# A product-key feed-forward layer: gathered rows weighed later, and split anew over ScalarE, VectorE and TensorE

## The chip, the cores and the metric

The kernel runs on one core of one Trainium2 chip. The metric is the device time of one execution in microseconds; lower is better. TensorE multiplies matrices, VectorE (DVE) and ScalarE (ACT) work on tiles in the on-chip memories, GpSimd (POOL) issues the indirect gathers, and SyncE (SP) issues the other transfers.

## The reference, cut to what matters

A tokenizer, an attention-like mixing layer and a product-key feed-forward layer stand one after the other over 64 x 132 tokens of 64 channels. The change touches the last one alone. For each token and each of 8 heads it picks 16 of 4096 table rows and sums them by their softmax weights; the sums of the key and the value table then serve as k and v of a causal attention.

```python
def _L0_ffn_ref(x, Wq_pk, pk_keys, Wq, keys_table, values_table, Wo):
    ...
        final_scores, pk_idx = jax.lax.top_k(score, FINAL_TOPK)
        final_indices = jnp.take_along_axis(index, pk_idx, axis=-1)
        final_scores = jax.nn.softmax(final_scores, axis=-1)
    ...
    k = jnp.einsum('bnhk,bnhkd->bnhd', kv_scores, keys_table[ind])
    v = jnp.einsum('bnhk,bnhkd->bnhd', kv_scores, values_table[ind])
    sim = jnp.einsum('bihd,bjhd->bhij', q, k)
    ...
    out = jnp.einsum('bhij,bjhd->bhid', attn, v)
```

## The kernel before, in words

`front` prepares the tokens, `main` does the feed-forward layer, `final` applies the last projection. `main` walks through 22 blocks of 384 tokens (3 tiles of 128), two per pass of a hardware loop. Every engine runs its own program, written out slot by slot: a block has 160 slots, and semaphores alone tie the engines together. An engine works strictly in the order written, so whatever stands behind a waiting instruction waits too.

Five of the eight heads are dense: in each of 32 slots TensorE makes the scores of 128 table rows (L948), masks those not chosen with `drop` (L952), and multiplies the table by the probabilities of two slots before (L923); ScalarE takes the exponential in between (`wt`, L1080). VectorE makes a mask `drop` for four slots at a time (L1294).

Three heads are gathered. VectorE's `list_rows` finds the 16 row numbers of each token (`row_of`, L1256) and their weights (`share`). GpSimd's `gather` (L809) waits for `row_of` and for a free buffer (`weighed`), and issues 16 indirect transfers per tile, one per chosen row, into `rows[t]`, [128 tokens, 16, 128]. Nine such tiles (three heads of three) make a block. `WEIGH` has for each of them the slot w in which its weighing begins:

- ScalarE (`scale_rows`, L1050) waits for the rows to land and scales the first four into `part[t]`, two in slot w+1 and two in slot w+2;
- VectorE (`weigh`, L1279) adds four more onto these in its slot w, and eight more in slot w+1, each with one `scalar_tensor_tensor`;
- TensorE (`turn_rows`, L918) transposes and sums the four partial sums in slot w+8, and ScalarE copies the result to `kvg_s` in slot w+9.

Beside all this runs `select`, which finds the chosen rows of the next heads in phases of 20 slots (`selecting` starts them 57 slots ahead), with its ranks (`rank`, L1205, which TensorE picks up at L848), and `attend`, the attention of the previous heads, also in phases of 20 slots; its VectorE step at L1313 (`oT`) waits for ScalarE's `inv_sums` (L1042), which is made in slot 19 of the phase. In each slot VectorE does `mask`, `attend`, `select`, `weigh`, in this order.

```python
for slot in range(SLOTS):
    ...
    attend(i, q * HEADS + slot // PHASE, slot % PHASE)
    select(i, *selecting(q, slot))
    for y in range(2):
        if slot - y in WEIGH:
            w = WEIGH.index(slot - y)
            weigh(i, q * NG + w // 3, w % 3, y)
```

Of the kernel before, what the change touches and what calls it, by code (L numbers as in the profile page):

```python
# [13 lines left out]
BLK, TILES = 384, 3  # L14
# [15 lines left out]
PHASES = (("d", 0), ("g", 0), ("d", 1), ("g", 1), ("d", 2), ("d", 3), ("g", 2), ("d", 4))  # L30
ATTENDS = (("d", 3, 1), ("g", 2, 1), ("d", 4, 1), ("d", 0, 0), ("d", 1, 0), ("g", 0, 0), ("d", 2, 0), ("g", 1, 0))
LEAD = 57
WEIGH = (6, 23, 39, 54, 71, 86, 108, 123, 136)
COMMON = (("top", 6), ("cut", 6), ("top2", 6), ("cand", 1), ("idx2", 1), ("best", 3))
AFTER = (("cand1", 3), ("best2", 3), ("cand2", 3), ("picked", 1))
STAGES = {"d": COMMON + AFTER + (("place", 1), ("key", 1), ("near", 3), ("shift", 1), ("near8", 3), ("near4", 1), ("near2", 1)),
# [456 lines left out]
def main(nc, ctx, sb, sem, bank, env):  # L493
# [11 lines left out]
    with ExitStack() as local:  # L505
        def sb(name, shape, dt=f32):
# [52 lines left out]
        row_of = [sb(f"row_of{j}", [128, TILES, TOP], u32) for j in range(3)]  # L559
        share = [sb(f"share{j}", [128, TILES, TOP]) for j in range(3)]  # L560
        rows = [sb(f"rows{t}", [128, TOP, 2 * C]) for t in range(TILES)]
        part = [sb(f"part{t}", [128, 4, 2 * C]) for t in range(TILES)]
        kvg_s = sb("kvg_s", [2 * C, BLK])

        kT = sb("kT", [128, ATT])
# [16 lines left out]
        names = ["scores", "probs", "dropped", "mixed", "kv_sb",  # L582
                 "sims", "sims_sb", "below", "top_exp", "total", "ln", "shifted",
                 "hi", "lo", "turned", "split_sb", "rank", "ranks_ps", "ranks_sb",
                 "far", "cell_exp", "rows_known", "scaled", "weighed", "turned_rows", "kvg_sb",
                 "q_ps", "q_sb", "v_ps", "v_sb", "negmax", "att_exp", "ln_sums", "inv_sums", "pt0", "pt0_sb",
                 "pt1", "pt1_sb", "pv", "o_sb", "step", "summed", "negmax2"]
        s = {n: sem("m_" + n) for n in names}
# [213 lines left out]
        @block.gpsimd  # L802
        def _(pool):
            def gather(i, b, x):
                hold(pool, s["rows_known"], i * (2 * NG) + (b * NG + x + 1), passed["pool"])
                for t in range(TILES):
                    hold(pool, s["weighed"], i * (6 * NG) + (3 * (b * NG + x) + t + 1), passed["pool"])
                    for r in range(TOP):
                        pool.indirect_dma_start(rows[t][:, r, :], None, tabg[x],  # L809
                                                bass.IndirectOffsetOnAxis(ap=row_of[x][:, t, r:r + 1], axis=0)).then_inc(d_rows[t], 16)  # L810

            with pool.Fori(0, NBLK // 2) as i:
                for q in range(2):
                    for x in range(NG):
                        gather(i, q, x)
# [3 lines left out]
        def _(pe):  # L819
# [89 lines left out]
            def turn_rows(i, q, slot, g, t):  # L909

                b, k, sub = selecting(q, slot)
                pe.wait_ge(s["weighed"], i * (6 * NG) + (3 * g + t + 4))
                pe.wait_ge(s["sims_sb"], i * (2 * HEADS) + (b * HEADS + k + 1 + (sub >= 14)))
                past = turned_until(b, k) - (sub < 3 and PHASES[k - 1][0] == "d")
                pe.wait_ge(s["ranks_sb" if sub in (3, 4) else "split_sb"], dense(i, past))
                hold(pe, s["kvg_sb"], i * (6 * NG) + (3 * g + t + 1), passed["pe"])
                for y in range(4):
                    last = nc.tensor.matmul(Gb, part[t][:, y, :], ident[:], start=(y == 0), stop=(y == 3))  # L918
                last.then_inc(s["turned_rows"], 1)

            def mix(c, p):
# [52 lines left out]
        def _(act):  # L974
# [69 lines left out]
            def scale_rows(i, g, t, half):  # L1044

                if half == 0:
                    act.wait_ge(d_rows[t], i * (512 * NG) + 256 * (g + 1))
                    act.wait_ge(s["turned_rows"], i * (6 * NG) + (3 * g + t + 1))
                for y in (2 * half, 2 * half + 1):
                    last = nc.scalar.activation(part[t][:, y, :], rows[t][:, y, :], ACT.Copy, scale=share[g % NG][:, t, y:y + 1])  # L1050
                if half == 1:
                    last.then_inc(s["scaled"], 1)

            def keep_rows(i, g, t):

# [12 lines left out]
            act.sem_inc(s["pt0_sb"], 1)  # L1068
            act.sem_inc(s["kv_sb"], 1)
            act.sem_inc(s["kvg_sb"], 1)  # L1070
            copy_scores(0, 0, 0)
            for slot in range(-LEAD, 0):
                select(0, *selecting(0, slot))
            with act.Fori(0, NBLK // 2) as i:
                for q in range(2):
                    for slot in range(SLOTS):
                        d, c = slot // CHUNKS, slot % CHUNKS
                        e = q * ND + d
                        act.wait_ge(s["scores"], scored(i, e, c))
                        nc.scalar.activation(wt[c % 4][:], score_b[c % 3][:, 0:BLK], ACT.Exp).then_inc(s["probs"], 1)  # L1080
                        if c == AHEAD:
                            keep_kv(i, e)
                        select(i, *selecting(q, slot))
                        attend(i, q * HEADS + slot // PHASE, slot % PHASE)
                        for y in range(2):
                            if slot - 1 - y in WEIGH:
                                w = WEIGH.index(slot - 1 - y)
                                scale_rows(i, q * NG + w // 3, w % 3, y)
                        if slot - 9 in WEIGH:
                            w = WEIGH.index(slot - 9)  # L1090
                            keep_rows(i, q * NG + w // 3, w % 3)
# [7 lines left out]
        def _(dve):  # L1099
# [171 lines left out]
            def weigh(i, g, t, half):  # L1271
                j = g % NG
                if half == 0:
                    dve.wait_ge(s["scaled"], i * (6 * NG) + (3 * g + t + 1))
                for r in ((4,), (8, 12))[half]:
                    for y in range(4):
                        if r > 4 and y % 2 == 0:
                            dve.wait_ge(s["summed"], 8 * (3 * g + t) + r - 8 + y + 2)
                        last = nc.vector.scalar_tensor_tensor(out=part[t][:, y, :], in0=rows[t][:, r + y, :], scalar=share[j][:, t, r + y:r + y + 1],  # L1279
                                                              in1=part[t][:, y, :], op0=ALU.mult, op1=ALU.add)  # L1280
                        if r < 12:
                            last.then_inc(s["summed"], 1)
                if half == 1:
                    last.then_inc(s["weighed"], 1)

# [11 lines left out]
            def attend(i, m, sub):  # L1297
# [9 lines left out]
                if sub == 7:  # L1307
                    dve.wait_ge(s["negmax2"], n + 1)
                    nc.vector.tensor_tensor(negmax[:, :, 1], negmax[:, :, 1], negmax[:, :, 2], ALU.min).then_inc(s["negmax"], 1)  # L1309
                if sub == 16:  # L1310
                    dve.wait_ge(s["inv_sums"], n + 1)
                    dve.wait_ge(d_o, i * (32 * HEADS) + 16 * (m + 1))
                    nc.vector.tensor_tensor(oT[:], Ck[0:C, 0:ATT], inv_sums[:], ALU.mult).then_inc(s["o_sb"], 1)  # L1313
# [17 lines left out]
            with dve.Fori(0, NBLK // 2) as i:  # L1331
                for q in range(2):
                    for slot in range(SLOTS):
# [2 lines left out]
                        if c % GROUP == 0:  # L1336
                            mask(i, e + (c // GROUP + 2) // GROUPS, (c // GROUP + 2) % GROUPS)
                        attend(i, q * HEADS + slot // PHASE, slot % PHASE)
                        select(i, *selecting(q, slot))
                        for y in range(2):  # L1340
                            if slot - y in WEIGH:
                                w = WEIGH.index(slot - y)
                                weigh(i, q * NG + w // 3, w % 3, y)

                dve.drain()
                dve.wait_ge(s["step"], step(2, 2, "near4"))
                dve.wait_ge(s["summed"], 48 * NG)
                dve.sem_clear(s["step"])
                dve.sem_clear(s["summed"])
                dve.sem_inc(s["step"], step(0, 2, "near4"))  # L1350
# [133 lines left out]
```

## Time and profile before

| | before |
|---|---|
| median of 3 runs | 6018.2 us (6013.81 to 6024.13) |
| profiled execution | 6009.31 us, span 6007.6 us |
| mean granted TensorE clock | 0.914 of full |
| busy: PE / PEld | 5134.1 (85%) / 3392.4 (56%) us |
| busy: DVE / ACT / POOL | 4739.9 (79%) / 3069.8 (51%) / 4018.8 (67%) us |

The span runs from the first to the last instruction of one execution; the few microseconds around it are the rest of its time. Busy shares are averages over the front part (until 465 us), the 22 blocks and the last projection. Views name an engine, a line of the kernel and the tiles written and read (`rows<-tabg,row_of`); an idle time has behind it what ended it. PE is TensorE's multiplying, PEld its loading of weights, which overlaps.

### The profile page before, as it was taken

How to read it: one execution, taken by the hardware profiler on the slowest of the kernel's cores; microseconds unless marked ns; L12 is line 12 of the kernel's file. 1: busy time of each engine (PE TensorE's matmuls, PEld its weight loads, DVE VectorE, ACT ScalarE, POOL GpSimd, SP SyncE). 2: the span in 40 equal slices, each digit the busy share in tenths (PEclk: the TensorE clock that was granted, in tenths of full speed). 3: DMA queues.
4: the chain of work that ended last, by engine and by line, in shares of the span. 5: the costliest groups of instructions: out<-in, count | busy, mean ns of one | idle time of the engine just before them, and what ended most of it. 6: DMA issues, size and time to landing. Idle time of an engine off the chain costs nothing. (4 is left out here: it accounts for less than half of the span.)

```text
span 6007.6 us, 112456 instructions
## 1 busy us (share of the span) xinstructions
PE 5134.1 (85%) x27121; PEld 3392.4 (56%) x27121; DVE 4739.9 (79%) x22539; ACT 3069.8 (51%) x7946; POOL 4018.8 (67%) x3206
## 2 busy tenths in 40 slices
PE   5547888898988988988899888898988889988978
PEld 3434555555555655555555555565555555555547
DVE  4568888888878987888788888887888878888860
ACT  2324555555555655555555555555555555555540
POOL 0007787787877877878778777787787877877830
PEclk7558999999999999999999999999999999999985
DMA  3015655555655656555555565555555655556534
GB/s 85 16 46 139 156 151 143 159 151 145 158 137 151 162 142 159 154 150 151 144 151 153 147 162 143 152 158 146 145 154 147 160 137 154 154 139 164 150 105 146
DMA packets 525578, 850.97 MB, mean 142 GB/s; under 512 B 218349, under 2 KB 400305, under 8 KB 510705
## 3 DMA queue, kind: packets, MB, share of 16 engines
q1 hardware_dynamic: 423537, 635.61, 39.8%
q0 software_dynamic: 101376, 207.82, 13.0%
q8 instruction: 255, 4.18, 0.3%
q14 instruction: 410, 3.36, 0.2%
HBM read 726.37 MB, written 79.00 MB: 134 GB/s over the span
## 5 line engine op out<-in xcount | busy, mean ns | idle before, releaser
L809 POOL DMA_INDIRECT rows<-tabg,row_of x3168 | 4005.5, 1264 | 1746.4 <-issue 1398.4
L923 PE MATMUL bank<-wt,tbl 128*128 128x384 f32 x7044 | 2938.3, 500 | 263.2 <-ACT wt L1080 262.3
L1080 ACT ACTIVATE wt<-bank 128x384 f32<-128x384 f32 x3520 | 1721.4, 490 | 1701.0 <-PE bank L952 1626.2
L923 PEld LDWEIGHTS bank<-wt,tbl 128*128 128x128 f32 x7044 | 1271.4, 195 | 527.2 <-ACT wt L1080 292.5
L948 PE MATMUL bank<-pairs,sel_score 128*128 128x384 f16 x3520 | 1171.0, 333 | 28.1 <-issue 22.4
L952 PE MATMUL bank<-drop,out 128*128 128x384 f16 x3520 | 1166.4, 331 | 5.6 <-DVE drop L1294 5.6
L1294 DVE TENSOR_TENSOR drop<-rep 128x1536 f16<-128x1536 f16 x882 | 831.9, 943 | 42.1 <-issue 30.8
L1279 DVE SCALAR_TENSOR_TENSOR part<-rows,share,part 128x128 f32<-128x128 f32 x2376 | 653.7, 340 | 50.1 <-ACT part L1050 49.3
L952 PEld LDWEIGHTS bank<-drop,out 128*128 128x128 f16 x3520 | 351.3, 100 | 491.9 <-issue 470.2
L948 PEld LDWEIGHTS bank<-pairs,sel_score 128*128 128x128 f16 x3520 | 362.2, 103 | 317.9 <-issue 58.9
L1313 DVE TENSOR_TENSOR oT<-bank,inv_sums 64x396 f32<-64x396 f32 x179 | 100.5, 561 | 557.5 <-ACT inv_sums L1042 554.2
L1050 ACT ACTIVATE part<-rows,share 128x128 f32<-128x128 f32 x792 | 272.9, 396 | 440.4 <-DMA rows<-tabg,row_of 440.1
L1183 DVE TENSOR_TENSOR near<-key_of,key 128x2048 uint16<-128x2048 uint16 x336 | 399.1, 1213 | 0.0
L1029 ACT ACTIVATE prob<-bank,negmax 66x66 f32<-66x66 f32 (+1 forms) x1074 | 307.3, 344 | 154.3 <-DVE negmax L1309 153.7
L918 PEld LDWEIGHTS bank<-ident,part 128*128 128x128 f32 x1584 | 208.6, 201 | 149.8 <-issue 132.0
L918 PE MATMUL bank<-ident,part 128*128 128x128 f32 x1584 | 229.2, 290 | 67.1 <-DVE part L1279 65.4
L904 PE MATMUL bank<-pT,v_s 66*128 66x132 f32 x1074 | 248.8, 315 | 10.0 <-issue 7.5
L888 PE MATMUL bank<-kT,qT 128*66 128x66 f32 (+1 forms) x2148 | 254.2, 256 | 0.0
L888 PEld LDWEIGHTS bank<-kT,qT 128*66 128x66 f32 x2148 | 202.9, 144 | 54.6 <-issue 48.7
L1116 DVE FIND_INDEX8 idx<-val,S 128x8 uint32<-128x64 f32 x1074 | 229.3, 214 | 0.0
L904 PEld LDWEIGHTS bank<-pT,v_s 66*128 66x128 f32 x1074 | 188.8, 207 | 70.8 <-issue 29.7
L1117 DVE MATCH_REPLACE8 S<-val,S 128x64 f32<-128x64 f32 x1074 | 218.9, 204 | 0.0
(188 smaller groups left out, 6635.1 us busy)
## 6 DMA issues: line engine op xcount, KB each, us to landing
tbl<-in_table SPq DMA_DIRECT2D x448, 512.0 KB
rep<-rk_d SPq DMA_DIRECT2D x444, 384.0 KB
rows<-tabg,row_of POOLq DMA_INDIRECT x3168
pairs<-split SPq DMA_DIRECT2D x888, 48.0 KB
rep<-rk_d SPq DMA_DIRECT2D x444, 48.0 KB
kv_d<-kv_s SPq DMA_DIRECT2D x111, 192.0 KB
kT<-kv_d SPq DMA_DIRECT2D x180, 99.0 KB
ya<-yT_d SPq DMA_DIRECT2D x180, 99.0 KB
```

The costliest lines, as they stand in the source:

```text
L809: pool.indirect_dma_start(rows[t][:, r, :], None, tabg[x], bass.IndirectOffsetOnAxis(ap=row_of[x][:, t, r:r + 1], axis=0)).then_inc(d_rows ...
L888: last = nc.tensor.matmul(dst[0:HALF, lo:lo + wide], qT[:, b * T + a * HALF:b * T + a * HALF + HALF], kT[:, b * T:b * T + wide], start=Fal ...
L904: nc.tensor.matmul(Ck[:, b * T:(b + 1) * T], v_s[:, 2 * b, :], pT[:, b * 198:b * 198 + T], start=True, stop=False)
L918: last = nc.tensor.matmul(Gb, part[t][:, y, :], ident[:], start=(y == 0), stop=(y == 3))
L923: last = nc.tensor.matmul(kv_b[p][:, 0:BLK], tbl[p][:, c, :], wt[c % 4][:], start=(c == 0), stop=(c == CHUNKS - 1))
L948: nc.tensor.matmul(score_b[c % 3][:, 0:BLK], sel_score[:, c % 8, :], pairs[p][:, z // 2, z % 2, :], start=True, stop=False)
L952: nc.tensor.matmul(score_b[c % 3][:, 0:BLK], out16[:], drop[(c // GROUP) % RING][:, c % GROUP, :], start=False, stop=True).then_inc(s["sco ...
L1029: last = nc.scalar.activation(prob[:, b * 198 + lo:b * 198 + lo + wide], src[0:HALF, at + lo:at + lo + wide], ACT.Exp, bias=negmax[:, b, a ...
L1080: nc.scalar.activation(wt[c % 4][:], score_b[c % 3][:, 0:BLK], ACT.Exp).then_inc(s["probs"], 1)
L1183: nc.vector.tensor_tensor(near[:, t].rearrange("p (a k) r -> p a k r", a=2), key_of[:], key[:, t].unsqueeze(2).broadcast_to([128, 2, NK, T ...
L1279: last = nc.vector.scalar_tensor_tensor(out=part[t][:, y, :], in0=rows[t][:, r + y, :], scalar=share[j][:, t, r + y:r + y + 1], in1=part[t ...
L1294: nc.vector.tensor_tensor(drop[m % RING][:], rep0[p][:, g:g + GROUP, :], rep1[p][:, z % 2, :].unsqueeze(1).broadcast_to([128, GROUP, BLK]) ...
```

## The change

The weighing of the nine tiles begins 2 to 11 slots later. ScalarE now scales eight of the 16 rows of a tile (the first four and the last four) into eight partial sums, two in each of the slots w+1 to w+4; VectorE adds rows 4 to 11 onto the first four partial sums, four in slot w and four in slot w+1; TensorE transposes and sums eight partial sums instead of four. `part` doubles, and a new semaphore `scaled_last` tells that the last four are scaled; GpSimd waits for it too before it writes `rows[t]` again. In VectorE's slots, `select` now comes behind `weigh`, except in slots that begin with a mask. The attention's `oT` moves from slot 16 of its phase to slot 18.

```diff
-WEIGH = (6, 23, 39, 54, 71, 86, 108, 123, 136)
+WEIGH = (8, 25, 42, 59, 77, 93, 112, 130, 147)
...
-        part = [sb(f"part{t}", [128, 4, 2 * C]) for t in range(TILES)]
+        part = [sb(f"part{t}", [128, 8, 2 * C]) for t in range(TILES)]
...
                     hold(pool, s["weighed"], i * (6 * NG) + (3 * (b * NG + x) + t + 1), passed["pool"])
+                    hold(pool, s["scaled_last"], i * (6 * NG) + (3 * (b * NG + x) + t + 1), passed["pool"])
...
-                for y in range(4):
-                    last = nc.tensor.matmul(Gb, part[t][:, y, :], ident[:], start=(y == 0), stop=(y == 3))
+                pe.wait_ge(s["scaled_last"], i * (6 * NG) + (3 * g + t + 4))
+                for y in range(8):
+                    last = nc.tensor.matmul(Gb, part[t][:, y, :], ident[:], start=(y == 0), stop=(y == 7))
...
                 for y in (2 * half, 2 * half + 1):
-                    last = nc.scalar.activation(part[t][:, y, :], rows[t][:, y, :], ACT.Copy, scale=share[g % NG][:, t, y:y + 1])
-                if half == 1:
-                    last.then_inc(s["scaled"], 1)
+                    r = y if y < 4 else y + 8
+                    last = nc.scalar.activation(part[t][:, y, :], rows[t][:, r, :], ACT.Copy, scale=share[g % NG][:, t, r:r + 1])
+                if half in (1, 3):
+                    last.then_inc(s[("scaled", "scaled_last")[half // 2]], 1)
...
-                        for y in range(2):
+                        for y in range(4):
                             if slot - 1 - y in WEIGH:
                                 w = WEIGH.index(slot - 1 - y)
                                 scale_rows(i, q * NG + w // 3, w % 3, y)
...
-                for r in ((4,), (8, 12))[half]:
-                    for y in range(4):
-                        if r > 4 and y % 2 == 0:
-                            dve.wait_ge(s["summed"], 8 * (3 * g + t) + r - 8 + y + 2)
...
+                r = 4 * half + 4
+                for y in range(4):
+                    if half and y % 2 == 0:
+                        dve.wait_ge(s["summed"], 4 * (3 * g + t) + y + 2)
+                    last = nc.vector.scalar_tensor_tensor(out=part[t][:, y, :], in0=rows[t][:, r + y, :], scalar=share[j][:, t, r + y:r + y + 1],
+                                                          in1=part[t][:, y, :], op0=ALU.mult, op1=ALU.add)
...
-                if sub == 16:
+                if sub == 18:
                     dve.wait_ge(s["inv_sums"], n + 1)
...
                         attend(i, q * HEADS + slot // PHASE, slot % PHASE)
-                        select(i, *selecting(q, slot))
+                        if c % GROUP == 0:
+                            select(i, *selecting(q, slot))
                         for y in range(2):
                             if slot - y in WEIGH:
                                 w = WEIGH.index(slot - y)
                                 weigh(i, q * NG + w // 3, w % 3, y)
+                        if c % GROUP:
+                            select(i, *selecting(q, slot))
```

Three places show how instructions move. The first is VectorE near the end of a block (slots 138 to 140), where the rows of the next block's first gather head are listed (`chosen`, `sixteen`, `rest` and then `row_of`, on which GpSimd waits) and where the third tile of the third gather head was weighed. Before:

```order
L1313 TENSOR_TENSOR oT<-bank,inv_sums 64x396
L1238 TENSOR_TENSOR chosen<-packed,picked 128x384
L1274 REGISTER_ALU
L1279 SCALAR_TENSOR_TENSOR part<-rows,share,part 128x128 x4
L1247 MAX sixteen<-chosen 128x8 x6
L1279 SCALAR_TENSOR_TENSOR part<-rows,share,part 128x128 x8
L1252 MATCH_REPLACE rest<-sixteen,chosen 128x64 x6
L1247 MAX sixteen<-rest 128x8 x6
L1292 REGISTER_ALU
L1294 TENSOR_TENSOR drop<-rep_0 128x1536
L1256 TENSOR_SCALAR row_of<-sixteen 128x48
```

After, from the mask ahead of `chosen` to `row_of`:

```order
L1296 REGISTER_ALU
L1298 TENSOR_TENSOR drop<-rep_0 128x1536
L1242 TENSOR_TENSOR chosen<-packed,picked 128x384
L1251 MAX sixteen<-chosen 128x8 x6
L1316 REGISTER_ALU
L1317 TENSOR_TENSOR oT<-bank,inv_sums 64x396
L1256 MATCH_REPLACE rest<-sixteen,chosen 128x64 x6
L1251 MAX sixteen<-rest 128x8 x6
L1296 REGISTER_ALU
L1298 TENSOR_TENSOR drop<-rep_0 128x1536
L1260 TENSOR_SCALAR row_of<-sixteen 128x48
```

The twelve adds on `part` stood ahead of `row_of`; now none does. That tile's first four adds follow 27 rows behind `row_of`.

The second is VectorE at slots 39 to 42, where a dense head's ranks are finished (`near`, `near`, `rank`, on which TensorE waits) beside the weighing of the first gather head's third tile. Before:

```order
L1199 TENSOR_TENSOR near<-near 128x1536
L1274 REGISTER_ALU
L1279 SCALAR_TENSOR_TENSOR part<-rows,share,part 128x128 x4
L1292 REGISTER_ALU
L1294 TENSOR_TENSOR drop<-rep_1 128x1536
L1202 TENSOR_TENSOR near<-near 128x768
L1279 SCALAR_TENSOR_TENSOR part<-rows,share,part 128x128 x8
L1205 TENSOR_TENSOR rank<-near 128x384
```

After:

```order
L1203 TENSOR_TENSOR near<-near 128x1536
L1296 REGISTER_ALU
L1298 TENSOR_TENSOR drop<-rep_1 128x1536
L1206 TENSOR_TENSOR near<-near 128x768
L1209 TENSOR_TENSOR rank<-near 128x384
L1278 REGISTER_ALU
L1283 SCALAR_TENSOR_TENSOR part<-rows,share,part 128x128 x4
L1212 TENSOR_TENSOR sc_lo<-sc,sc_hi 128x384
L1283 SCALAR_TENSOR_TENSOR part<-rows,share,part 128x128 x4
```

`rank` stood behind twelve adds; now it stands ahead of them, and the eight that are left are in two runs of four with `sc_lo` between.

The third is ScalarE at the first tile of the block, among its exponentials (`wt`) and the copies of the split scores. Before:

```order
L990 ACTIVATE ranks<-bank,rk_bias,rk_scale 128x384
L1047 REGISTER_ALU
L1050 ACTIVATE part<-rows,share 128x128 x2
L1079 REGISTER_ALU
L1080 ACTIVATE wt<-bank 128x384
L1050 ACTIVATE part<-rows,share 128x128 x2
L1079 REGISTER_ALU
L1080 ACTIVATE wt<-bank 128x384
L998 ACTIVATE split<-bank 128x384
```

After:

```order
L1084 ACTIVATE wt<-bank 128x384
L1000 ACTIVATE split<-bank 128x384
L1049 REGISTER_ALU
L1053 ACTIVATE part<-rows,share 128x128 x2
L1083 REGISTER_ALU
L1084 ACTIVATE wt<-bank 128x384
L1000 ACTIVATE split<-bank 128x384
L1053 ACTIVATE part<-rows,share 128x128 x2
L1083 REGISTER_ALU
L1084 ACTIVATE wt<-bank 128x384
L1031 ACTIVATE prob<-bank,negmax 66x66
L1031 ACTIVATE prob<-bank,negmax 66x132
```

The pairs of scalings stand two slots later, beside `split` and attention's exponentials (`prob`); two more pairs follow in the next two slots. TensorE's rows keep their places but for the new slots of `turn_rows`, each with eight matmuls of `part` instead of four.

## Rows read from the trace of the kernel before

**Rows 1.** Busy time of each engine in one block: stretch, length, engines (instructions), clock, DMA.

```profile
2885.40:3127.50 242.10, 215.91 (x1126) 139.67 (x1125) 202.63 (x994) 132.51 (x348) 182.52 (x144) 0.95 0.57 151
```

**Rows 2.** Waits in that block: who waited for whom, total us, times, longest.

```profile
DVE oT L1313 <- ACT inv_sums L1042: 24.1, 6, 11.7
...
ACT part L1050 <- DMA rows<-tabg,row_of: 17.4, 4, 10.9
POOL rows L809 <- DVE row_of L1256: 16.6, 1, 16.6
...
PE bank L848 <- DVE rank L1205: 8.2, 4, 4.3
```

**Rows 3.** The tile `rows`, whole run: duration min/median/max ns, first and last start.

```profile
L809 POOL DMA_INDIRECT rows<-tabg,row_of x3168: 939/947/3867, 465.9 to 5777.2; - x198
```

**Rows 4.** Groups by line, whole run: busy us, mean ns | idle before, by releaser.

```profile
L809 POOL DMA_INDIRECT rows<-tabg,row_of x3168 | 4005.5, 1264 | 1746.4 <-issue 1398.4 <-DVE row_of L1256 348.0
...
L1279 DVE SCALAR_TENSOR_TENSOR part<-rows,share,part 128x128 f32<-128x128 f32 x2376 | 653.7, 340 | 50.1 <-ACT part L1050 49.3
```

**Rows 5.** GpSimd's waits, whole run, as in rows 2.

```profile
POOL rows L809 <- issue: 1398.4, 3147, 439.7
```

**Rows 6.** Timeline where that block ends: start us, length us, engine, line.

```profile
3110.59 0.94 POOL L809 DMA_INDIRECT rows<-tabg,row_of  x1 [0.30 <-issue]
...
3115.10 0.69 ACT L1050 ACTIVATE part<-rows,share 128x128 f32<-128x128 f32 x2 [10.91 <-DMA rows<-tabg,row_of]
...
3118.72 0.56 DVE L1313 TENSOR_TENSOR oT<-bank,inv_sums 64x396 f32<-64x396 f32 x1 [11.75 <-ACT inv_sums L1042]
...
3126.37 0.18 DVE L1256 TENSOR_SCALAR row_of<-sixteen 128x48 uint32<-128x48 uint32 x1
...
3127.50 0.94 POOL L809 DMA_INDIRECT rows<-tabg,row_of  x1 [15.96 <-DVE row_of L1256]
```

**Rows 7.** Timeline of TensorE: starts of three slots; the second has a `turn_rows`.

```profile
3000.27 0.33 PE L948 MATMUL bank<-pairs,sel_score 128*128 128x384 f16 x1
...
3001.24 0.33 PE L948 MATMUL bank<-pairs,sel_score 128*128 128x384 f16 x1
...
3003.10 0.33 PE L948 MATMUL bank<-pairs,sel_score 128*128 128x384 f16 x1
```

**Rows 8.** L948 alone, three stretches: slots 66-85, 86-105, 142-149; columns as in rows 1.

```profile
3733.94:3759.51 25.57, 6.53 (x20) 2.02 (x20) 1.00 0.82 217
3759.52:3784.59 25.07, 6.53 (x21) 2.02 (x20) 1.00 0.40 120
3847.68:3858.65 10.97, 2.81 (x9) 0.83 (x8) 0.94 0.30 96
```

**Rows 9.** Timeline of VectorE's adds and the gathers beside them, three cases.

```profile
2921.12 0.94 POOL L809 DMA_INDIRECT rows<-tabg,row_of  x1 [0.30 <-issue]
2921.26 1.12 DVE L1279 SCALAR_TENSOR_TENSOR part<-rows,share,part 128x128 f32<-128x128 f32 x4
...
2923.24 2.18 DVE L1279 SCALAR_TENSOR_TENSOR part<-rows,share,part 128x128 f32<-128x128 f32 x8
2923.62 3.49 POOL L809 DMA_INDIRECT rows<-tabg,row_of  x1 [0.30 <-issue]
2925.34 0.95 DVE L1294 TENSOR_TENSOR drop<-rep 128x1536 f16<-128x1536 f16 x1
...
3094.23 2.17 DVE L1279 SCALAR_TENSOR_TENSOR part<-rows,share,part 128x128 f32<-128x128 f32 x8
3095.05 2.19 POOL L809 DMA_INDIRECT rows<-tabg,row_of  x1 [0.30 <-issue]
```

**Rows 10.** Timeline of ScalarE: a split copy, an exponential, a pair of scalings.

```profile
3012.05 0.48 ACT L998 ACTIVATE split<-bank 128x384 f16<-128x384 f16 x1
3012.63 0.49 ACT L1080 ACTIVATE wt<-bank 128x384 f32<-128x384 f32 x1
...
3015.44 0.70 ACT L1050 ACTIVATE part<-rows,share 128x128 f32<-128x128 f32 x2
```

More of the change, by code:

```diff
@@ L584, in main @@
                  "hi", "lo", "turned", "split_sb", "rank", "ranks_ps", "ranks_sb",
-                 "far", "cell_exp", "rows_known", "scaled", "weighed", "turned_rows", "kvg_sb",
+                 "far", "cell_exp", "rows_known", "scaled", "scaled_last", "weighed", "turned_rows", "kvg_sb",
                  "q_ps", "q_sb", "v_ps", "v_sb", "negmax", "att_exp", "ln_sums", "inv_sums", "pt0", "pt0_sb",
@@ L1070, in _ @@
             act.sem_inc(s["kvg_sb"], 1)
+            act.sem_inc(s["scaled_last"], 3)
             copy_scores(0, 0, 0)
@@ L1274, in weigh @@
                     dve.wait_ge(s["scaled"], i * (6 * NG) + (3 * g + t + 1))
-                for r in ((4,), (8, 12))[half]:
-                    for y in range(4):
-                        if r > 4 and y % 2 == 0:
-                            dve.wait_ge(s["summed"], 8 * (3 * g + t) + r - 8 + y + 2)
[L1279 to L1282, printed above, removed]
+                r = 4 * half + 4
[4 more added lines that the diff above has]
+                                                          in1=part[t][:, y, :], op0=ALU.mult, op1=ALU.add)
+                    if half == 0:
+                        last.then_inc(s["summed"], 1)
                 if half == 1:
@@ L1343, in _ @@
                                 weigh(i, q * NG + w // 3, w % 3, y)
+                        if c % GROUP:
+                            select(i, *selecting(q, slot))
                 dve.drain()
                 dve.wait_ge(s["step"], step(2, 2, "near4"))
-                dve.wait_ge(s["summed"], 48 * NG)
+                dve.wait_ge(s["summed"], 24 * NG)
                 dve.sem_clear(s["step"])
```

## The prediction

> **What bounds the kernel now.** I read three things in turn: who waited for whom over one repeat of the steady part, the timeline round the longest of those waits, and the durations that fix each engine's own pace.
>
> A block is 160 slots. In the middle of the run one block is 242.1 us from a first gather to the next one [rows 1]. GpSimd is idle once in it, for 16.6 us, waiting for VectorE's `row_of`; ScalarE waits 17.4 us for gathered rows, 10.9 of them at one place [rows 2]. Over the whole run the gathers start at 465.9 us and the last one at 5777.2 [rows 3]. Between these GpSimd's time is 4005.5 us of instructions and 348.0 us of waits for `row_of` [rows 4], about one of 16.6 per block, and 1398.4 - 439.7 = 958.7 us of issue gaps (the 439.7 is the wait ahead of the first) [rows 5]. These sum to 5312.2; 465.9 + 5312.2 = 5778.1, which is when the last gather is issued. So per block GpSimd needs 4964.2 / 22 = 225.6 us, and 16.6 us are a wait.
>
> That wait closes a ring [rows 6]. The last gather instruction of a block ends at 3111.53. ScalarE, at slot 137, stands until those rows land (3115.10). It has later exponentials and `inv_sums` behind it; VectorE stands for `inv_sums` until 3118.72 and does `row_of` at 3126.37; GpSimd goes on at 3127.50. TensorE is stopped inside it too. So a block is 225.6 us of gathers plus a 16 us hand-over, and neither TensorE nor VectorE sets it: VectorE is busy 202.6 of 242.1 [rows 1].
>
> **TensorE's own pace.** A plain slot takes 0.97 us, and one with four transposes of `part` 1.86 [rows 7], so those cost 0.89. Two clean runs of 20 slots, one such step in each, take 25.57 us (behind a dense head) and 25.07 (behind a gather head) [rows 8], at full clock (the 2.4 GHz level). Five heads of eight are dense and there are nine steps: 5 x 25.57 + 3 x 25.07 + 0.89 = 204.0 us per block. The other 38 us are waits.
>
> **The change, part by part.**
>
> Later weighing. The third tile of the third gather head is scaled from slot 148, not 137. `row_of` of the next head stands at slot 140, now ahead of that tile's adds in VectorE's order, so the hand-over leaves the ring: GpSimd can start the next head without a break, since its 16 gathers per tile need only `row_of` and a buffer freed three tiles earlier. Worth up to 16.6 us a block. What replaces it must come 22 times. After the last landing ScalarE at slot 148 may still stand; that costs TensorE a wait but holds no `row_of`. The nearest thing that could is tile two of that head, scaled from slot 131: it is landed a tile (225.6 / 9 = 25 us) ahead of tile three, and from slot 134 to 144 TensorE has about 17 us to do, so `row_of` is some microseconds early. I allow 1.2 us a block for blocks in which it isn't.
>
> Half of the adds removed. Per tile four of twelve `scalar_tensor_tensor` go: 792 x 0.275 us (653.7 / 2376 [rows 4]) = 218 us of VectorE, 9.9 a block. VectorE isn't the bound, so this is worth nothing by itself. But gathers are held up by them. A gather instruction is 0.947 us at its median [rows 3]. One that met a run of eight adds took 2.19, so lost 1.24; one that met eight and a mask behind them took 3.49, lost 2.54; one beside a run of four took 0.94, lost nothing [rows 9]. All gathers together lost 4005.5 - 3168 x 0.947 = 1005 us, 45.7 a block. In before's order every tile has a run of eight, about three of nine with a mask directly behind: 6 x 1.24 + 3 x 2.54 = 15.1 at most; less what the masks would take alone (three times about 0.5, being half as long as eight adds) I take 13. Now the runs are of four, except for tiles at slots 8 and 112, where two runs meet: 2 x 1.24 + 14 runs at 0 to 0.5, I take 0.25, = 6. So 7 us are saved. Masks and the dense heads' long compares that used to fall into GpSimd's idle 16.6 us now meet gathers: (45.7 - 13) x 16.6 / 225.6 = 2.4 us back. GpSimd: 225.6 - 7 + 2.4 = 221.0 us. The bounds are 225.6 (runs of four lose as much as eight did) and 225.6 - 13 = 212.6.
>
> The Trainium skill (SBUF — State Buffer, Who interferes with whom) says that an instruction with two SBUF inputs contends only with a GpSimd instruction that reads SBUF, and infers that descriptor generation is left alone, since it needs the write interface. By it fewer adds would shorten no gather; 3.49 against 0.94 us in [rows 9] speaks against it.
>
> Eight transposes. TensorE takes 9 x 0.89 = 8.0 us more a block: 212.0. On before's ring this would be hidden under GpSimd; now 9 us of room are left.
>
> ScalarE. Eight activations per tile instead of four, a pair in each of four slots. A pair is 0.70 us and the exponential 0.49, against 0.97 us of a plain slot [rows 10]: 0.22 us behind per slot, caught up elsewhere, since TensorE takes a probability two slots later. Where a split copy (0.48 [rows 10]) or attention's exponentials stand in the same slots, 0.7 us behind per slot: at slots 9 to 12 and 131 to 134 that is 2.8 us against 1.45 us of lead (two plain slots less an exponential), so 1.4 us each; 0.4 us at three other tiles. 4 us a block; TensorE 216.
>
> `oT` two slots later, weighing behind the ranks. VectorE waits for `inv_sums` after two of the dense heads' compares (2.34 us) instead of before them. TensorE's waits for `rank`, 8.2 us a block [rows 2], should go almost wholly; one place (slot 66) gets a weighing in front of its ranks, about 1.2 us. They lay beside GpSimd's time and pay nothing now, but keep TensorE below 221.
>
> Sum: 22 x (221.0 + 1.2) = 4888 us from the first gather to the last. Ahead of it 465.9. After it 6007.6 - 5778.1 = 229.5, less TensorE's 11 slots that now lie ahead of the last landing (eight of them take 10.97 [rows 8], eleven about 14), plus 0.9 for the last tile's transposes: 216. 465.9 + 4888 + 216 = 5570 of span, 5572 with the 1.7 us around it. The median of the runs lies 0.15% above the profiled execution (6018.2 to 6009.3): **5580 us**, 7.3% faster.
>
> **Rivals.**
> *Gathers keep their 225.6 us.* Only the hand-over goes: 465.9 + 22 x 226.8 + 216, with the same margins 5681. For it: masks and compares make most of the 45.7 us. Against: [rows 9]. The page's rule above leads here.
> *TensorE becomes the bound.* If gathers come to 214 or less, TensorE's 216 and a little jitter set the block: about 217, 5466. For it: ranks' waits go; against: two-thirds of the loss isn't adds.
> *New waits on ScalarE or VectorE.* Four loaded ScalarE slots per tile, or `oT`'s successors, stretch a block to 230 to 240: 5750 to 5970.
> *Slower.* An add now stands ahead of `select` in its slot and waits for ScalarE's second pair, two slots later: up to 2 x 0.97 + 0.49 + 0.70 = 3.1 us in which all of VectorE's selecting, ranks and `row_of` are queued behind it. If all nine pay it, VectorE is 202.6 - 9.9 + 24.1 (its waits for `inv_sums` [rows 2]) + 28 = 245: 465.9 + 22 x 245 + 216 = 6072, 6080 as a median, 1.0% slower. It decides from 2.8 us per tile on. Against: the distance was two slots before as well, and adds waited 49.3 us in all then [rows 4], 0.25 per tile; and 11.75 of the 24.1 is the ring's own wait.
>
> **Chances.** Forecast (5520 to 5630) 0.55; gathers unshortened 0.2; TensorE 0.12; new waits 0.08; slower 0.04; no change 0.01. The range reaches to 5460 below and 5700 above, which leaves out most of the last three and the low end of the TensorE case. 0.2% is about what a measurement of this kernel can tell from no change. Faster 0.94, same 0.02, slower 0.04.
>
> **What would show it.** Right: GpSimd's waits for `row_of` fall from 348 us to under 60; its mean gather falls from 1264 ns to about 1230; ScalarE still waits for rows, mostly at slot 148; `rank` waits shrink. If the gather's mean stays at 1264, the first rival holds. Wrong: GpSimd idle for `row_of` again, with a late VectorE or ScalarE named in front of it.

## The result, and the profile after

The kernel after takes 5563.14 us (median of four runs, 5559.14 to 5572.31) against 6016.95 us for the kernel before in the same session (four runs, 6013.81 to 6024.13). The ratio is 0.9246, 95% interval 0.923 to 0.9262: 7.5% faster. The profiled execution of after is the slowest of its four, 5572.31 us, with a span of 5570.6.

The groups by line of after; the columns are those of [rows 4], busy us and mean ns, then idle time before and what ended it:

```profile
L810 POOL DMA_INDIRECT rows<-tabg,row_of x3168 | 3918.5, 1237 | 1409.4 <-issue 1409.1 <-DVE part L1283 0.3
...
L1053 ACT ACTIVATE part<-rows,share 128x128 f32<-128x128 f32 x1584 | 547.8, 400 | 93.9 <-DMA rows<-tabg,row_of 93.3
L1283 DVE SCALAR_TENSOR_TENSOR part<-rows,share,part 128x128 f32<-128x128 f32 x1584 | 444.8, 343 | 276.7 <-ACT part L1053 274.8
```

The 348.0 us in which GpSimd waited for `row_of` [rows 4] are gone but for one wait of 2.4 us, which the view counts as "issue". The mean gather fell from 1264 to 1237 ns. In their place stands a wait that was small before: the adds of VectorE wait 274.8 us for ScalarE's scaled rows, 49.3 before [rows 4].

The waits of after over the whole run (total us, times, longest):

```profile
POOL rows L810 <- issue: 1409.1, 3167, 441.5
...
DVE oT L1317 <- ACT inv_sums L1044: 166.9, 91, 6.9
...
ACT part L1053 <- DMA rows<-tabg,row_of: 93.3, 45, 4.6
PE bank L849 <- DVE rank L1209: 78.6, 34, 15.8
```

And the tile `rows` of after, columns as in [rows 3]:

```profile
L810 POOL DMA_INDIRECT rows<-tabg,row_of x3168: 941/948/5131, 467.8 to 5352.9; - x198
```

The steady part adds up as it did before: 3918.5 us of gathers and 1409.1 - 441.5 = 967.6 us of issue gaps make 4886.1, and 467.8 + 4886.1 = 5353.9, where the last gather ends. That is 222.1 us a block for 22 blocks. What is left behind it is 5570.6 - 5353.9 = 216.7.

Where the hand-over of [rows 6] was, the timeline of after shows this (start us, length us, engine, line):

```profile
2905.13 1.72 POOL L810 DMA_INDIRECT rows<-tabg,row_of  x1 [0.31 <-issue]
...
2905.95 0.18 DVE L1260 TENSOR_SCALAR row_of<-sixteen 128x48 uint32<-128x48 uint32 x1
...
2908.40 1.31 POOL L810 DMA_INDIRECT rows<-tabg,row_of  x1 [0.30 <-issue]
...
2910.02 0.95 POOL L810 DMA_INDIRECT rows<-tabg,row_of  x1 [0.30 <-issue]
...
2912.78 0.69 ACT L1053 ACTIVATE part<-rows,share 128x128 f32<-128x128 f32 x2 [0.29 <-DMA rows<-tabg,row_of]
```

`row_of` is written from 2905.95 to 2906.13, while the old block's last gathers are still being issued. The last of them ends at 2909.71, and the next block's first starts 0.30 us later, the ordinary gap. ScalarE comes to the last tile only at 2912.78 and waits 0.29 us, with no `row_of` behind it. The room isn't large: counted over the trace, the first gather of a block starts 1.04 to 5.13 us after the end of its `row_of`, and in five of the 21 hand-overs at the low end, 1.04 or 1.05, about where it started in before when it had waited (0.94 to 0.96). Four of these five start no more than 0.03 us late; the fifth is the wait of 2.4 us.

Over the whole stretch of gathers, columns as in [rows 1], of before:

```profile
465.90:5778.10 5312.20, 4716.66 (x24618) 3050.69 (x24618) 4444.76 (x21795) 2900.67 (x7592) 4005.44 (x3168) 0.95 0.57 151
```

And of after:

```profile
467.80:5353.90 4886.10, 4725.51 (x26233) 3154.39 (x26234) 4249.75 (x21050) 3105.55 (x8393) 3918.21 (x3168) 0.99 0.63 164
```

TensorE is busy about as long as before, but in 426 us less: 97% of the stretch. Its granted clock there rises from 0.95 to 0.99 of the 2.4 GHz level; what that alone is worth wasn't separated. GpSimd is busy with instructions or their gaps for all but 2 us of it. Two engines now run neck and neck, which the experiments have to take apart.

### The profile page after: what moved, and what is told of

Read it like the earlier page. It is cut to its first block and busy times, and to the rows that moved or that the text cites. A ratio compares the mean times of both kernels' runs of the same rounds, so it can differ in the third digit from the quotient of the medians.

```text
span 5570.6 us, 115823 instructions
## 1 busy us (share of the span) xinstructions
PE 5137.4 (92%) x28705; PEld 3493.1 (63%) x28705; DVE 4536.3 (81%) x21747; ACT 3269.7 (59%) x8738; POOL 3931.8 (71%) x3206
## 5 line engine op out<-in xcount | busy, mean ns | idle before, releaser
L810 POOL DMA_INDIRECT rows<-tabg,row_of x3168 | 3918.5, 1237 | 1409.4 <-issue 1409.1
L925 PE MATMUL bank<-wt,tbl 128*128 128x384 f32 x7044 | 2868.5, 489 | 42.4 <-ACT wt L1084 41.1
L925 PEld LDWEIGHTS bank<-wt,tbl 128*128 128x128 f32 x7044 | 1236.0, 190 | 304.3 <-ACT wt L1084 78.3
L950 PE MATMUL bank<-pairs,sel_score 128*128 128x384 f16 x3520 | 1150.9, 327 | 16.8 <-issue 11.3
L954 PE MATMUL bank<-drop,out 128*128 128x384 f16 x3520 | 1149.0, 326 | 5.8 <-DVE drop L1298 5.8
L1283 DVE SCALAR_TENSOR_TENSOR part<-rows,share,part 128x128 f32<-128x128 f32 x1584 | 444.8, 343 | 276.7 <-ACT part L1053 274.8
L1053 ACT ACTIVATE part<-rows,share 128x128 f32<-128x128 f32 x1584 | 547.8, 400 | 93.9 <-DMA rows<-tabg,row_of 93.3
L950 PEld LDWEIGHTS bank<-pairs,sel_score 128*128 128x128 f16 x3520 | 353.9, 101 | 295.8 <-issue 20.4
L920 PEld LDWEIGHTS bank<-ident,part 128*128 128x128 f32 x3168 | 382.4, 194 | 76.2 <-issue 52.5
L920 PE MATMUL bank<-ident,part 128*128 128x128 f32 x3168 | 398.9, 280 | 21.8 <-issue 21.4
L1317 DVE TENSOR_TENSOR oT<-bank,inv_sums 64x396 f32<-64x396 f32 x179 | 99.7, 557 | 166.9 <-ACT inv_sums L1044 166.9
L898 PEld LDWEIGHTS bank<-ident,prob 66*66 66x66 f32 x1611 | 133.7, 114 | 127.3 <-issue 80.5
```

Of the source, the lines that this page charges most:

```text
L810: pool.indirect_dma_start(rows[t][:, r, :], None, tabg[x], bass.IndirectOffsetOnAxis(ap=row_of[x][:, t, r:r + 1], axis=0)).then_inc(d_rows ...
L925: last = nc.tensor.matmul(kv_b[p][:, 0:BLK], tbl[p][:, c, :], wt[c % 4][:], start=(c == 0), stop=(c == CHUNKS - 1))
L950: nc.tensor.matmul(score_b[c % 3][:, 0:BLK], sel_score[:, c % 8, :], pairs[p][:, z // 2, z % 2, :], start=True, stop=False)
L954: nc.tensor.matmul(score_b[c % 3][:, 0:BLK], out16[:], drop[(c // GROUP) % RING][:, c % GROUP, :], start=False, stop=True).then_inc(s["sco ...
L1053: last = nc.scalar.activation(part[t][:, y, :], rows[t][:, r, :], ACT.Copy, scale=share[g % NG][:, t, r:r + 1])
```

## The experiments

**1. The new slots alone.** The kernel before with one line changed, so the split of the rows, `oT` and the order of adds and `select` are those of before.

```diff
-WEIGH = (6, 23, 39, 54, 71, 86, 108, 123, 136)
+WEIGH = (8, 25, 42, 59, 77, 93, 112, 130, 147)
```

> The kernel before with the later weighing slots alone; split, order and oT as before. Ring theory (the hand-over from the last landing to row_of left GpSimd's ring, and gathers then run without a break): GpSimd's waits for row_of near 0, gathers at 225.6 us per block plus 2.4 us for masks and compares that fell into the idle time, 465.9 + 22 x 228 + 216 = 5698, so 5670 to 5725. Split theory (the gain comes from fewer adds and the new order, the slots only make room for them): 6000 to 6030, and the 16 us wait stays.

Measured 5670.89 us, ratio 0.9431 (0.9414 to 0.9448). The gathers, by line:

```profile
L809 POOL DMA_INDIRECT rows<-tabg,row_of x3168 | 4022.8, 1270 | 1402.2 <-issue 1399.7 <-DVE row_of L1256 2.5
```

The wait for `row_of` falls from 348.0 to 2.5 us and the gathers are no shorter than before. So the slots alone bring 345 us of the gain, and they bring it by the hand-over.

**2. The last slot back.** The kernel after, with its ninth weighing eleven slots earlier.

```diff
-WEIGH = (8, 25, 42, 59, 77, 93, 112, 130, 147)
+WEIGH = (8, 25, 42, 59, 77, 93, 112, 130, 136)
```

> The changed kernel with the last of the nine weighing slots back at 136. Ring theory: the third tile's adds stand ahead of row_of again, so some 16 us of GpSimd's waiting per block come back: 22 x 16 = 350 us, 5880 to 5950. Rival (all nine slots matter together, or the gain comes from the split): 5560 to 5650.

Measured 5873.42 us, ratio 0.9759 (0.9739 to 0.9778): 310 us of the gain are gone again, 14 us a block, a little under the range. Its waits:

```profile
POOL rows L810 <- issue: 1709.1, 3167, 439.8
...
ACT part L1053 <- DMA rows<-tabg,row_of: 347.1, 54, 15.2
...
PE bank L920 <- ACT S L979: 270.5, 22, 14.2
```

One number in the ninth place of a table carries the ring. ScalarE again stands for the last tile's rows, up to 15.2 us, and TensorE 22 times, once a block, for a copy of scores queued behind that on ScalarE. GpSimd's idle time grows by 300 us, but here the view puts it under "issue" and names no `row_of`; the timing, not the label, shows what it was:

```profile
3052.06 0.19 DVE L1260 TENSOR_SCALAR row_of<-sixteen 128x48 uint32<-128x48 uint32 x1
3053.28 0.95 POOL L810 DMA_INDIRECT rows<-tabg,row_of  x1 [15.07 <-issue]
```

All 21 such stretches (13.4 to 17.8 us) stand ahead of a block's first gather, which starts 1.04 to 1.06 us after the end of `row_of`.

**3. The old split.** The kernel after with ScalarE scaling four rows, VectorE adding twelve and TensorE summing four; slots, `oT` and order stay new.

```diff
-        part = [sb(f"part{t}", [128, 8, 2 * C]) for t in range(TILES)]
+        part = [sb(f"part{t}", [128, 4, 2 * C]) for t in range(TILES)]
...
-                r = 4 * half + 4
-                for y in range(4):
...
+                for r in ((4,), (8, 12))[half]:
+                    for y in range(4):
```

> The changed kernel with the old split: four rows scaled, twelve added, four transposes; slots, order and oT as changed. Adds hold up gathers (forecast): GpSimd's gathers lengthen from 1237 ns to about 1260 to 1280, 226 to 228 us per block, 5650 to 5705. Rival, after the Trainium skill's SBUF page (an instruction with two SBUF inputs leaves descriptor generation alone): gathers stay near 1237 ns and the time at 5550 to 5580.

Measured 5690.15 us, ratio 0.9454 (0.9432 to 0.9475). The gathers, by line:

```profile
L809 POOL DMA_INDIRECT rows<-tabg,row_of x3168 | 4042.2, 1276 | 1405.1 <-issue 1405.1
```

GpSimd has no break here either, so nearly all of the 127 us against after lies in its own pace: 1276 against 1237 ns makes 3168 x 0.039 = 124 us. The adds do lengthen the gathers: those that start while VectorE is in an add lose 228.0 us here, counted over the trace against 0.945 us each, and 66.1 in after.

**4. Twelve rows of 16.** The kernel after, gathering twelve rows a tile; ScalarE's second four take rows 8 to 11 in place of 12 to 15, which are left out. VectorE's and TensorE's instructions are unchanged.

```diff
-                    for r in range(TOP):
+                    for r in range(12):
...
-                    r = y if y < 4 else y + 8
+                    r = y if y < 4 else y + 4
```

> The changed kernel with 12 of 16 rows gathered per tile; rows 8 to 11 stand in for the four left out, so all work of the other engines is unchanged. If GpSimd sets the block at 222 us, it now needs 167 us and TensorE sets it at 212 us of work plus some 4 us of ScalarE's: 467.8 + 22 x 216 + 205 = 5425, so 5390 to 5460, and no waits for rows are left. Rival (another engine or the whole loop of semaphores holds the block near 222 as well): 5530 to 5570.

Measured 5539.5 us, ratio 0.9214 (0.9198 to 0.9231), in the rival's range: a quarter of GpSimd's work is gone and 24 us come of it. Something else stands at 221.0 us a block (mean of 20 blocks, from the starts of TensorE's score matmuls of L950). It shows on VectorE and TensorE (timeline):

```profile
2993.94 1.12 DVE L1283 SCALAR_TENSOR_TENSOR part<-rows,share,part 128x128 f32<-128x128 f32 x4
...
2997.72 0.54 DVE L1206 TENSOR_TENSOR near<-near 128x768 uint16<-128x768 uint16 x1
2998.18 1.12 DVE L1283 SCALAR_TENSOR_TENSOR part<-rows,share,part 128x128 f32<-128x128 f32 x4
2999.24 0.54 DVE L1209 TENSOR_TENSOR rank<-near 128x384 f16<-128x384 uint16 x1
...
3000.01 0.48 PE L849 MATMUL bank<-ident,rank 128*128 128x128 f16 x3 [3.31 <-DVE rank L1209]
```

Both runs of adds of the tile at slot 59 stand ahead of `rank`, 2.2 us of work, and TensorE waits 3.31 us for `rank` at slot 66.

**5. `oT` back at 16.** The kernel after, one line.

```diff
-                if sub == 18:
+                if sub == 16:
```

> The changed kernel with oT back in slot 16 of its phase. TensorE's pace (221 us per block, as the run with twelve gathers has it) stands right behind GpSimd's 222: two compares (2.34 us) now come behind oT's wait, and the waits for rank grow by up to 2 us at each of five heads, 5 us per block over GpSimd's pace: 5620 to 5680. Rival (GpSimd alone sets the block, ranks have room): 5550 to 5580.

Measured 5663.71 us, ratio 0.9412 (0.9397 to 0.9426). Its waits:

```profile
POOL rows L810 <- issue: 1645.3, 3166, 442.1
DVE oT L1317 <- ACT inv_sums L1044: 542.2, 160, 8.4
...
PE bank L849 <- DVE rank L1209: 177.3, 67, 15.8
```

Its gathers by line:

```profile
L810 POOL DMA_INDIRECT rows<-tabg,row_of x3168 | 3766.8, 1189 | 1645.9 <-issue 1645.3 <-DVE row_of L1260 0.6
```

`oT` stands for `inv_sums` again, 542.2 us against 166.9 in after, `rank` comes late behind it, and the block is set by TensorE and its waits, with GpSimd idle for some 237 us (1645.3 - 442.1 less 966 of gaps). So moving `oT` is worth 100 us here. In the two kernels with the old split, experiments 1 and 3, GpSimd sets the pace, and having `oT` and the order new rather than old gave nothing (5671 us without, 5690 with).

**6. `select` ahead of the adds in every slot.** The kernel after, with the order within a slot as it was before.

```diff
-                        if c % GROUP == 0:
-                            select(i, *selecting(q, slot))
+                        select(i, *selecting(q, slot))
...
-                        if c % GROUP:
-                            select(i, *selecting(q, slot))
```

> The changed kernel with select ahead of weigh in every slot, as before. Gather theory: masks and adds stand side by side more often, gathers lengthen by 1 to 2 us per block: 5585 to 5620. VectorE theory: the part of select that finishes the ranks no longer queues behind adds that wait for ScalarE, TensorE's waits at slots 66 and 67 shrink, and GpSimd's pace stays: 5550 to 5575.

Measured 5624.61 us, ratio 0.9349 (0.9334 to 0.9363): 61 us of the gain hang on the order, a little more than either theory gave. It is the gather theory's mechanism: GpSimd sets the pace, and its gathers are longer, by 2.7 us a block where the theory gave 1 to 2, although there are no more adds:

```profile
L810 POOL DMA_INDIRECT rows<-tabg,row_of x3168 | 3978.2, 1256 | 1406.6 <-issue 1406.6
```

So what lengthens a gather is how VectorE's instructions stand together, not only how many there are.

**7. The slots moved by one or three.** The kernel after, with the runs of adds taken apart from other adds and from the ranks.

```diff
-WEIGH = (8, 25, 42, 59, 77, 93, 112, 130, 147)
+WEIGH = (7, 25, 42, 62, 77, 93, 113, 130, 147)
```

> The changed kernel with three weighing slots moved: 8 to 7 and 112 to 113 (two runs of eight adds become four of four), 59 to 62 (adds leave the stretch between a mask and the ranks at slot 61). Both paces fall: GpSimd by about 2.7 us per block to 219.4, TensorE by about 5 to 216: 467.8 + 22 x 220 + 217 = 5526, so 5505 to 5545. Rival (gathers don't care how the adds are grouped): GpSimd keeps 222 us, 5550 to 5575.

Measured 5471.69 us, ratio 0.9101 (0.9088 to 0.9113): faster than both kernels, 1.6% under after. Its gathers by line:

```profile
L810 POOL DMA_INDIRECT rows<-tabg,row_of x3168 | 3800.7, 1200 | 1418.7 <-issue 1418.3 <-DVE part L1283 0.3
```

TensorE's wait for `rank`, which was 78.6 us:

```profile
PE bank L849 <- DVE rank L1209: 49.9, 32, 15.8
```

The gathers lose 118 us. Three numbers of the table did that, and more than was expected of them: the time is 33 us below the range. How much each of the three gave wasn't separated.

**8. Twelve rows, and slot 62.** Experiment 4 (rows 12 to 15 left out as there) with one number changed.

```diff
-WEIGH = (8, 25, 42, 59, 77, 93, 112, 130, 147)
+WEIGH = (8, 25, 42, 62, 77, 93, 112, 130, 147)
```

> The run with twelve gathers (rows 8 to 11 stand in for the four left out) with the fourth weighing slot moved from 59 to 62. If the 5.2 us at slots 66 to 68, TensorE's wait for a rank behind adds that wait for ScalarE, are what held it at 221 us per block: 216, 5540 - 22 x 5 = 5430, so 5410 to 5460. Rival (the wait only moves to another slot): 5520 to 5550.

Measured 5461.1 us, ratio 0.9079 (0.9065 to 0.9093), 78 us under experiment 4 and 1 us above its range. The same place as there:

```profile
2960.58 0.56 DVE L1209 TENSOR_TENSOR rank<-near 128x384 f16<-128x384 uint16 x1
2961.05 1.13 DVE L1283 SCALAR_TENSOR_TENSOR part<-rows,share,part 128x128 f32<-128x128 f32 x4
...
2961.38 0.33 PE L849 MATMUL bank<-ident,rank 128*128 128x128 f16 x3 [1.54 <-DVE rank L1209]
```

The adds now stand behind `rank`, and TensorE waits 1.54 us instead of 3.31. Over the whole run its waits for `rank` fall from 91.9 to 45.8 us; another 27 us of the 78 are TensorE's own busy time in the stretch of the gathers, 4689.10 against 4661.70, where its granted clock is 0.99 in experiment 4 and 1.00 here. So the place at slot 66 was the main part of what held TensorE in experiment 4.

**9. The first foldings between the compares.** Experiment 7, and in the dense heads the three long compares are no longer back to back: the folding `near8` of a tile is done between its compare and the next one, where before all three foldings followed all three compares.

```diff
+                    else:
+                        after_step("near_" + "ab"[t - 1])
+                        nc.vector.tensor_tensor(near8[:, t - 1], near[:, t - 1, :, 0:8], near[:, t - 1, :, 8:16], ALU.min).then_inc(s["step"], 1)
...
-                    for t in range(TILES):
+                    for t in (2,):
```

> The run with the three slots moved (runs apart), and in it two of the three first foldings of a dense head (near8) brought forward: each stands between two compares (near) instead of behind all three, so that the stretch compare, mask, compare, compare (2.4 us lost by gathers, four times a block) is cut, and 1.26 us less stands between oT's wait and the ranks. If both paces (GpSimd and TensorE, 217 us each) fall by 1.5 to 2.5 us per block: 5415 to 5445. Rival (foldings hold gathers up as compares do, or waits for the compare just ahead of them cost VectorE what is saved): 5460 to 5485.

Measured 5453.23 us, ratio 0.907 (0.9057 to 0.9083), the fastest kernel of the study, by an interval that just clears that of experiment 7, and between the two ranges: one of the two paces fell, not both. The gathers by line:

```profile
L810 POOL DMA_INDIRECT rows<-tabg,row_of x3168 | 3673.3, 1160 | 1532.1 <-issue 1532.1
```

The stretch of all gathers, columns as in [rows 1]:

```profile
467.40:5232.00 4764.60, 4678.67 (x26191) 3143.38 (x26192) 4254.25 (x21013) 3109.77 (x8382) 3673.32 (x3168) 1.00 0.64 168
```

The gathers lose another 127 us, yet the kernel gains 18. GpSimd's own pace is now (3673.3 + 966) / 22 = 210.9 us a block, and the block takes 217.1 by the starts of TensorE's score matmuls, as in experiment 7 (217.2): TensorE, busy 98% of the stretch, is the bound, and GpSimd idles for 125 us.

## Why the prediction was right, and where it wasn't

It said 5580 us and 5563 came, by the mechanism it named; that the gathers' part came out so near is partly luck. Point by point:

*The hand-over.* 16.6 us a block were to go; they went whole. Experiment 1 takes them away by the slots alone, experiment 2 brings 14 us back by one slot. Of the 1.2 us a block that the prediction allowed for late `row_of`s 0.1 came: in the block shown `row_of` is there 3.9 us before the gather that needs it (2906.13 against 2910.02), and late `row_of`s cost some 2 us in all 22 blocks. This term was too high by 1.1.

*Shorter gathers.* 221.0 us of GpSimd a block were predicted from 225.6; 222.1 were measured. The saving was 3.5, not 4.6, and the two errors cancel within 0.1 us a block. Its cause, fewer adds, is shown by experiment 3.

Behind the 3.5 stand larger pieces than the prediction had. Sorted by what VectorE was in when a gather started, the time that gathers lost to adds fell from 14.7 to 3.0 us a block, 11.7 where the prediction had 7; elsewhere 7.7 came back where it had 2.4, above all because those that start in a folding (`near<-near`) lost 0.4 us a block in before and 14.4 in after. (The gaps between gathers took 0.4 us a block more.)

One reading was wrong: the gather beside four adds in [rows 9] had started 0.14 us ahead of the first of them (2921.12 against 2921.26), so it doesn't show that such a run costs nothing. Over the trace of before, 56 of the 141 gathers that start in a run of four are lengthened. The price of 0.25 us a run was not too low all the same: they lost 29.2 us over 198 runs, 0.15 each. And the adds aren't the whole story: with the old split the new order makes the gathers longer, not shorter (1276 ns against 1270), and with the new split the old order costs 19 ns of mean (experiment 6). With the old order the new split takes only 45 us off the gathers (4022.8 in experiment 1, 3978.2 in experiment 6, which also has `oT` at 18), with the new order 124. The prediction priced runs by their length and their masks alone and had no term for the order.

*TensorE's pace.* It was forecast at 216 and so held to be 5 us clear of GpSimd. Experiment 4 measures 221. This is the step that failed in size. Its 212.0 us of work hold: TensorE is busy 212.63 us in a block of experiment 9. Two of the terms on top were wrong. The one for slot 66, "a weighing in front of its ranks, about 1.2 us", counted one of the two runs of adds that stand there; experiment 4 shows both, and a wait for `rank` of 3.31 us where experiment 8, with the adds behind, has 1.54. What hung on it is 78 / 22 = 3.5 us a block. The one for ScalarE, 4 us at its full slots, has hardly a trace: in the waits of after TensorE's matmuls stand 41.1 us in all for exponentials, under 2 a block, and some of that where rows are late, as in the next fence. With slot 66 cleared the block still takes 217.5 us (experiment 8), and what fills the 5 us beyond the work isn't taken apart. The forecast was saved by GpSimd, which was just slower: 222.1 against 221.0.

*The rivals.* Unshortened gathers are refuted by experiment 3. "TensorE becomes the bound" needed gathers under 214 us, and in experiment 9 they come to 210.9 and it happens, at 5453 us (5466 was its price). The slower case is there in small: the adds wait 274.8 us for ScalarE, 1.4 us a tile, where 2.8 was the point of decision. One such wait, in after at slot 59:

```profile
3013.55 0.69 ACT L1053 ACTIVATE part<-rows,share 128x128 f32<-128x128 f32 x2 [3.54 <-DMA rows<-tabg,row_of]
...
3014.67 0.91 PE L925 MATMUL bank<-wt,tbl 128*128 128x384 f32 x2 [2.34 <-ACT wt L1084]
3014.91 0.68 ACT L1053 ACTIVATE part<-rows,share 128x128 f32<-128x128 f32 x2
...
3015.62 1.18 DVE L1283 SCALAR_TENSOR_TENSOR part<-rows,share,part 128x128 f32<-128x128 f32 x4 [1.06 <-ACT part L1053]
...
3021.78 0.33 PE L849 MATMUL bank<-ident,rank 128*128 128x128 f16 x3 [2.10 <-DVE rank L1209]
```

ScalarE waits 3.54 us for rows, the add 1.06 us for ScalarE, and `rank` is late for TensorE. Because GpSimd is the bound, this only takes up room that TensorE had.

*What was to be seen.* GpSimd's wait under 60 us: 2.4. A mean near 1230 ns: 1237. Smaller `rank` waits: 207.0 us before, 78.6 after, of which 15.8 lie in the program's opening. Wrong: ScalarE's waits for rows aren't mostly at slot 148. Summed over the blocks, 49.1 of their 93.3 us are ahead of the fifth tile (slot 78), 33.1 ahead of the fourth, and 5.2 ahead of the ninth.

*The page on SBUF.* The Trainium skill (SBUF — State Buffer, Who interferes with whom) infers that a VectorE instruction with two SBUF inputs leaves descriptor generation alone. The runs differ: one third of such adds fewer makes the mean gather 1237 instead of 1276 ns (experiment 3), and masks and compares, which also have two, hold a gather up in the fence below. The measurement decides. The Trainium skill's rule in the same section, that such an instruction contends with a GpSimd instruction that reads SBUF, may still cover the case, since a gather takes its row numbers from `row_of`; whether that reading is what collides, no run here separates.

## What to carry to other kernels

Before pricing a faster step, look for the ring it stands in: here one late reader of the last tile stopped the engine that fetches the next, and a table entry was worth more (310 us) than a third of the adds (127 us, and with the old order less). When the bound falls away, the next one may stand 1 us behind it, so measure it by making the first engine's work smaller, as experiment 4 does. And where gathers are issued on GpSimd, the order of VectorE's long instructions is worth a try, since parting back-to-back compares took 127 us off the 807 that experiment 7's gathers took beyond 3168 x 0.945; the run itself gained 18 us by it, since TensorE is the bound by then.

## What the hardware showed unasked

A gather instruction that starts while VectorE is in a mask, a compare or a folding ends, as a rule, 0.82 us after the end of that instruction or of one close behind it. The timeline of VectorE in after, with a mask, two compares and three foldings:

```profile
3008.99 0.96 DVE L1298 TENSOR_TENSOR drop<-rep 128x1536 f16<-128x1536 f16 x1 [3.08 <-DMA rep<-rk_d]
3009.86 2.35 DVE L1187 TENSOR_TENSOR near<-key_of,key 128x2048 uint16<-128x2048 uint16 x2
...
3012.68 1.88 DVE L1195 TENSOR_TENSOR near<-near 128x1024 uint16<-128x1024 uint16 x3
```

The gathers on GpSimd that start beside them:

```profile
3009.54 1.23 POOL L810 DMA_INDIRECT rows<-tabg,row_of  x1 [0.30 <-issue]
3011.07 1.97 POOL L810 DMA_INDIRECT rows<-tabg,row_of  x1 [0.30 <-issue]
3013.34 2.05 POOL L810 DMA_INDIRECT rows<-tabg,row_of  x1 [0.30 <-issue]
```

The three end at 3010.77, 3013.04 and 3015.39; the mask, the second compare and the last folding end at 3009.95, 3012.21 and 3014.56: 0.82, 0.83 and 0.83 us earlier. The mask and the compare beside it let one gather through between them; the three foldings didn't. Counted over the trace of after, 1205 gathers last over 100 ns longer than 0.945 us, and 1158 of them end within 0.025 us of 0.82 behind the end of some VectorE instruction; moments taken at random do so in 17%. All 1205 start while VectorE is in an instruction; of the 460 that start in none of them, none is lengthened.

But not every instruction holds a gather up. Of the gathers that start with 0.25 us or more of a VectorE instruction left, all 564 in a mask are lengthened, 173 of 174 in a compare, 208 of 209 in a folding and 53 of 110 in an add, and none of 53 in `oT` or in a reduction to `negmax`, which take 0.55 us each but read TensorE's result (`bank`). The same work of VectorE in experiment 9:

```profile
2920.51 1.21 DVE L1190 TENSOR_TENSOR near<-key_of,key 128x2048 uint16<-128x2048 uint16 x1
2921.65 0.97 DVE L1301 TENSOR_TENSOR drop<-rep 128x1536 f16<-128x1536 f16 x1
2922.54 0.68 DVE L1189 TENSOR_TENSOR near<-near 128x1024 uint16<-128x1024 uint16 x1
2923.14 1.21 DVE L1190 TENSOR_TENSOR near<-key_of,key 128x2048 uint16<-128x2048 uint16 x1
2924.39 0.69 DVE L1189 TENSOR_TENSOR near<-near 128x1024 uint16<-128x1024 uint16 x1
2925.00 1.22 DVE L1190 TENSOR_TENSOR near<-key_of,key 128x2048 uint16<-128x2048 uint16 x1
```

And the gathers beside it:

```profile
2921.63 0.95 POOL L810 DMA_INDIRECT rows<-tabg,row_of  x1 [0.30 <-issue]
2922.88 1.16 POOL L810 DMA_INDIRECT rows<-tabg,row_of  x1 [0.30 <-issue]
2924.35 0.95 POOL L810 DMA_INDIRECT rows<-tabg,row_of  x1 [0.30 <-issue]
2925.60 1.44 POOL L810 DMA_INDIRECT rows<-tabg,row_of  x1 [0.30 <-issue]
```

Four gathers lose 0.7 us together here, where three lost 2.4 above. What makes a pair of instructions leave a gap that a gather gets through stays open; no run here measures it by itself.
